# A fused attention and mixture-of-experts kernel: opening written out flat with routing first, three weight chunks per attention batch, one-hot matrices in column pairs

## The diff under test

The attention's loop splits three chunks per batch instead of two, so 18 chunks are done when it ends. Each batch's third chunk goes into the slot of its first, and is split as the batch's last step on ScalarE and on VectorE. The opening's loops are written out: VectorE makes the first choice ahead of the last attention product, the second choice before the first tile's low parts, and the places before the second's; TensorE's ranks product comes ahead of the first down product. ScalarE starts the first tile's SiLU without waiting for the last attention output. The list products come one tile earlier. The one-hot matrices are laid out as pairs of columns, so that the comparisons read and write steps of one element, and the matmul reads every second element. GpSimd does one gather beforehand whose result is overwritten, and takes more of the loads.

```diff
@@ -44,7 +44,8 @@
 CHUNK = 1024
 CE = 4
 NCH = (E + 1) * CE
-CH_OPEN = NCH - 2 * N1
+CH_ATT = 24
+CH_POOL = 32
 WARM = 44
 SLOT = 2.0 ** -12
...
@@ -169,11 +170,12 @@
         cx = carve([NG + 1, E], f16)
         iota_e, iota_m = carve([NG, E], f32), carve([2, 16], f32)
         br2s = carve([E], f32)
+        spot = carve([NG, E], f32)
         assert at[0] <= 8 * 2 * CHUNK
         at[0] = 8 * 2 * CHUNK
-        oh = carve([4 * TB, P + COLS], f16)
+        oh_r, oh_c = carve([2 * TB, P, 2], f16), carve([2 * TB, COLS, 2], f16)
         prow, pcol = carve([NG * 2], f16), carve([NG * 2], f16)
-        iota_p, iota_c = carve([P], f16), carve([COLS], f16)
+        iota_p, iota_c = carve([P, 2], f16), carve([COLS, 2], f16)
         tok = carve([NG * 2], f16)
         sm = carve([12, NG], f32)
...
@@ -446,24 +453,37 @@
             count(iota_e, [[0, NG], [1, E]])
             count(iota_m, [[-P, 2], [TILE, 16]], base=P)
             count(iota_h, [[0, 1]], by_partition=1)
-            count(iota_p, [[1, P]])
-            count(iota_c, [[1, COLS]])
+            count(iota_p, [[1, P], [0, 2]])
+            count(iota_c, [[1, COLS], [0, 2]])
             count(tok[:, 0:NG], [[SEQ, NB // 2], [1, TB], [0, 2]], base=-(ROWS // 2), by_partition=TB)
             count(tok[:, NG:2 * NG], [[SEQ, NB // 2], [1, TB], [0, 2]], base=1, by_partition=TB).then_inc(consts_up, 1)
             pool.wait_ge(consts_up, 3)
             second = tok.rearrange("p (g s) -> p g s", s=2)[:, :, 1]
             pool.tensor_scalar(second, second, SLOT, None, ALU.mult).then_inc(consts_up, 1)

-            with pool.Fori(0, CH_OPEN // 2) as g:
+            with pool.Fori(0, CH_ATT // 2) as g:
                 for q in range(2):
                     pool.wait_ge(w_lo, g * 2 + q + 1)
                     pool.dma_start(stage[:, q, :],
                                    wts[ds(g * 2 + q, 1)].rearrange("a p n -> (a p) n")).then_inc(w_in[q], 16)

+            for r in range(2):
+                pool.wait_ge(rows_st[r], (NB // 2 + 1) * 16)
+            pool.memset(idxc[:, 0, :], 0).then_inc(warm_d, 1)
+            pool.wait_ge(warm_d, 1)
+            pool.indirect_dma_start(out=b2b[:, E, :].bitcast(f16), out_offset=None, in_=rows_d[:, :],
+                                    in_offset=bass.IndirectOffsetOnAxis(ap=idxc[:, 0, 0:1], axis=0)).then_inc(warm_in, 16)
+            pool.wait_ge(warm_in, 16)
+
             pool.wait_ge(n_d, NB * 4 + 4)
             pool.dma_start(b2b[:, :, :].rearrange("p e c -> p (e c)"),
                            b2.to_broadcast([P, (E + 1) * C])).then_inc(b2_in, 16)
             pool.dma_start(bob, bo.to_broadcast([P, C])).then_inc(b2_in, 16)
+
+
+            for c in range(CH_ATT, CH_POOL):
+                pool.wait_ge(w_lo, c + 1)
+                pool.dma_start(stage[:, c % 2, :], wts[c]).then_inc(w_in[c % 2], 16)

             pool.wait_ge(list_d, 1)
...
@@ -609,8 +629,15 @@
                     ins = A(kvo[:, 0, h, 0:C + 1], bank[KO_B[h]][:, 0:C + 1], ACT.Copy, scale=S_KV / (S_KX * S_VO))
                 ins.then_inc(ko_hi, 1)

-            def chunk(b, i):
-                split_hi(i % 2, b + (1 + i // 2), chunk_of(b * 2 + i, 0))
+            def chunk(g, q, i):
+                split_hi((q + i) % 2, g * 3 + (1 + (3 * q + i) // 2), chunk_of(g * 6 + (q * 3 + i), 0))
+
+            def chunk_hi(*cs):
+                for c in cs:
+                    if c < CH_POOL:
+                        split_hi(c % 2, c // 2 + 1, chunk_of(c, 0))
...
@@ -620,12 +647,13 @@
                 kvo_hi(b)
                 k_part(b + 1, 1)
                 x_hi(b + 2, q, g + 1)
-                chunk(b, 0)
+                chunk(g, q, 0)
                 xT_hi(b + 2, q, g + 1)
                 xT_lo(b + 2, q)
-                chunk(b, 1)
+                chunk(g, q, 1)
                 q_part(b + 1, 0)
                 q_part(b + 1, 1)
+                chunk(g, q, 2)

             act.preload_act_table(ACT.Sqrt)
...
@@ -660,18 +688,15 @@
             k_part(b + 1, 0)
             kvo_hi(b)
             k_part(b + 1, 1)
-            chunk(b, 0)
-            chunk(b, 1)
+            chunk_hi(18, 19)
             for h in range(2):
                 q_part(b + 1, h)
             b = NB - 1
             kxT_hi(b)
-            chunk(b - 1, 2)
+            chunk_hi(20)
             kvo_hi(b)
-            chunk(b, 1)
-            chunk(b, 2)
+            chunk_hi(21)
             act.preload_act_table(ACT.Silu)
-            chunk(b, 3)


...
-            opening_chunks(0)
             silus(2, 0, 0)
-            opening_chunks(1)
-            with act.Fori(1, N1 // 2 - 1) as g:
-                for q in range(2):
-                    opening(g, q)
+            for u in range(2):
+                act.wait_ge(base_st[u], NB // 2 * 16)
+            act.wait_ge(route_d, 1)
+            chunk_hi(24, 25)
+            silus(3, 1, 0)
+            chunk_hi(26, 27)
+            silus(4, 0, 0)
+            chunk_hi(28, 29)
+            silus(5, 1, 0)
+            chunk_hi(30, 31)
+            silus(6, 0, 0)
             act.wait_ge(tab_ps, 5)
-            opening_chunks(N1 - 2)
-            silus(N1 - 1, 1, 0)
-            opening_chunks(N1 - 1)
+            chunk_hi(32)
+            silus(7, 1, 0)
+            chunk_hi(33, 34, 35)
             act.wait_ge(et_d, 1)

...
@@ -774,9 +798,13 @@
                 V.scalar_tensor_tensor(out=lo, in0=stage[:, q, :], scalar=S_W, in1=hi,
                                        op0=ALU.mult, op1=ALU.subtract).then_inc(w_lo, 1)

-            def chunk(b, i):
-                c = b * 2 + i
-                split_lo(c + 2, i % 2, chunk_of(c, 0), chunk_of(c, 1))
+            def chunk(g, q, i):
+                c = g * 6 + (q * 3 + i)
+                split_lo(c + 2, (q + i) % 2, chunk_of(c, 0), chunk_of(c, 1))
...
@@ -944,18 +973,10 @@
             k_part(b + 1, 1)
             logits(b + 1)
             attend(b, 0, b // 2)
-            chunk(b, 0)
-            chunk(b, 1)
+            chunk_lo(18, 19)
             for h in range(2):
                 q_part(b + 1, h)
-            b = NB - 1
-            kxT_lo(b)
-            chunk(b - 1, 2)
-            kvo_lo(b)
-            chunk(b, 1)
-            attend(b, 1, b // 2, LAST_B)
-            chunk(b, 2)
-            chunk(b, 3)
+            kxT_lo(NB - 1)


...
-                return r.rearrange("p (a n) -> p a n", a=1).to_broadcast([P, 4 * TB, n])
+                return r.rearrange("p (a n) b -> p a n b", a=1).to_broadcast([P, 2 * TB, n, 2])

             def pairs(v, m, n):
-                return v[:, ds(m * (4 * TB), 4 * TB)].rearrange("p (k a) -> p k a", a=1).to_broadcast([P, 4 * TB, n])
+                return v[:, ds(m * (4 * TB), 4 * TB)].rearrange("p (k a b) -> p k a b", a=1, b=2).to_broadcast([P, 2 * TB, n, 2])

             def columns_equal(m):
                 dve.wait_ge(tab_ps, m + 1)
-                V.tensor_tensor(oh[:, :, P:], ramp(iota_c, COLS), pairs(pcol, m, COLS), ALU.is_equal).then_inc(eq_d, 1)
+                V.tensor_tensor(oh_c, ramp(iota_c, COLS), pairs(pcol, m, COLS), ALU.is_equal).then_inc(eq_d, 1)

             def columns_rows(m):
                 dve.wait_ge(eq_d, m + 1)
-                V.tensor_tensor(oh[:, :, P:], oh[:, :, P:], pairs(tok, m, COLS), ALU.mult).then_inc(oh_d, 1)
+                V.tensor_tensor(oh_c, oh_c, pairs(tok, m, COLS), ALU.mult).then_inc(oh_d, 1)

             def partitions_equal(m):
-                V.tensor_tensor(oh[:, :, 0:P], ramp(iota_p, P), pairs(prow, m, P), ALU.is_equal).then_inc(oh_d, 1)
+                V.tensor_tensor(oh_r, ramp(iota_p, P), pairs(prow, m, P), ALU.is_equal).then_inc(oh_d, 1)

...
+                q = J % 2
+                dve.wait_ge(bs_in[q], J // 2 * 16 + 16)
+                dve.wait_ge(y_st[q], J // 2 * 16 + 16)
                 y_rows(J, q, base_o[:, q, :].rearrange("p (h c) -> p h c", h=2))

-            def opening(g, q, m, last=False):
-
-                J = g * 2 + q
-                h_parts(J + 1, 1 - q)
+            def one_hots(m):
+
                 columns_equal(m)
-                chunks(J)
                 columns_rows(m)
-                if last:
-                    partitions_equal(m)
-                shared_out(J, q, g)
-                if not last:
-                    partitions_equal(m)
+                partitions_equal(m)

             def list_rows():
...
@@ -1133,34 +1147,53 @@
                 V.scalar_tensor_tensor(out=dst_i[:, :], in0=row, scalar=float(ROWS // 2 - 1), in1=place,
                                        op0=ALU.add, op1=ALU.add).then_inc(list_d, 1)

+            first_choice()
+            kvo_lo(NB - 1)
+            chunk_lo(20, 21)
+            attend(NB - 1, 1, NB // 2 - 1, LAST_B)
+            second_choice()
             h_parts(0, 0)
-            for i in (4, 5):
-                chunk(b, i)
-            choices()
-            h_parts(1, 1)
-            gates()
-            shared_out(0, 0, 0)
-            chunks(0)
-            h_parts(2, 0)
```

(179 more changed lines are left out.)

## The program it belongs to

```python
def reference(x, W_qkv, W_out, b_out, Wr1, br1, Wr2, br2, Ws1, bs1, Ws2, bs2, We1, be1, We2, be2):
    # x: (8, 512, 256) float32; 8 experts, hidden 1024, the best 2 per token
    xn = layernorm(x)
    return x + attention(xn) + ffn(xn)

def attention(x):
    q, k, v = split(einsum('bnd,ed->bne', x, W_qkv), 3)
    q = relu(q) + 1e-6
    k = relu(k) + 1e-6
    kv = einsum('bnd,bne->bde', k, v)
    z = 1.0 / (einsum('bnd,bd->bn', q, k.sum(axis=1)) + 1e-6)
    return einsum('bne,fe->bnf', einsum('bnd,bde,bn->bne', q, kv, z), W_out) + b_out

def ffn(x):
    xf = x.reshape(-1, 256)
    gates = softmax(relu(xf @ Wr1 + br1) @ Wr2 + br2)
    tg, ti = top_k(gates, 2)
    tg = softmax(tg / 2)
    out = silu(xf @ Ws1 + bs1) @ Ws2 + bs2            # the shared expert
    for e in range(8):
        h = silu(xf @ We1[e] + be1[e]) @ We2[e] + be2[e]
        out = out + sum(tg * (ti == e))[:, None] * h
    return out
```

## Where the time went without the edit

| what | before |
|---|---|
| time, median of 3 (lowest to highest) | 720.36 us (719.64 to 723.13) |
| the profiled execution's own time, and its span | 721.28 us, 719.2 us |
| TensorE busy (matmul) | 691.7 us, 96% |
| VectorE, ScalarE busy | 380.9 us (53%), 397.2 us (55%) |
| TensorE busy in 55 to 75 us, 75 to 95 us (attention's loop) | 19.95 of 20 us, 20.00 of 20 us |
| VectorE busy in 50 to 70 us, ScalarE | 17.10 of 20 us, 15.05 of 20 us |
| one batch of the loop, from one first-chunk low part (85.75 us) to the next (101.71 us) | 15.96 us |
| high part of a chunk, ScalarE L557, mean of one | 1056 ns |
| low part of a chunk, VectorE L774, mean of one | 1218 ns |
| layernorm statistics of a batch, VectorE L784 | 1.40 us |
| second start of `kxT_hi` in this window, ScalarE L603 | 105.74 us |
| one-hot passes, VectorE L1051, L1055, L1058, mean of one (4 of each) | 1335, 1333, 2284 ns |
| TensorE busy and granted clock, 184 to 222 us | 34.85 of 38 us, 0.96 |
| TensorE busy and granted clock, 222 to 234 us | 7.46 of 12 us, 0.87 |
| 48 down products after a wait of 2.80 us, and elsewhere | 7.08 us, 5.40 us |

### Profiler output for the unedited kernel

The page is one execution under the profiler, slowest core; times in us unless marked ns, Lnnn a source line. Parts: engine busy times, 40 slices in busy tenths (PEclk is TensorE's granted clock), DMA queues, the critical chain, the costliest instruction groups (busy, mean ns, idle before and its releaser), DMA issues.

```text
span 719.2 us, 19928 instructions
## 1 busy us (share of the span) xinstructions
PE 691.7 (96%) x6436; PEld 599.4 (83%) x6437; DVE 380.9 (53%) x743; ACT 397.2 (55%) x823; POOL 212.4 (30%) x313
## 2 busy tenths in 40 slices
PE   6999999989897899999999999999999999999996
PEld 5777777778786788888888888888888888888885
DVE  6788887668999433323332332333233222248787
ACT  4777767577764364554554455455445544555541
POOL 3000000010000535445444544544445344121110
PEclk9999999999999899999999999999999999999998
DMA  8467765484455533323222222322323123348764
GB/s 267 150 220 229 257 211 207 170 260 132 160 175 176 169 75 76 77 66 80 76 70 80 78 76 66 80 78 68 80 73 81 46 68 68 99 141 268 237 201 146
DMA packets 75303, 95.96 MB, mean 133 GB/s; under 512 B 43936, under 2 KB 52256, under 8 KB 75136
## 3 DMA queue, kind: packets, MB, share of 16 engines
q1 hardware_dynamic: 62784, 55.57, 26.1%
q0 software_dynamic: 12480, 39.86, 17.9%
HBM read 57.91 MB, written 28.18 MB: 120 GB/s over the span
## 4 chain that ended last, share of the span: by engine, by line
PE 80%; DVE 10%; DMA 5%; ACT 2%; issue 2%; SPq 0%; DVEq 0%; POOLq 0%; ACTq 0%
PE bank L1436 32%; PE bank L1401 30%; DMA weight_stage<-in_wts 3%; PE bank L1412 3%; PE bank L1289 3%; PE bank L1330 2%; DVE expert_weights L774 2%; PE bank L1307 2%; PE bank L1281 2%; PE bank L1269 1%; PE bank L1319 1%; ACT expert_weights L557 1%; PE bank L1275 1%; DMA router_w_f<-in_wr 1%; DVE weight_stage L1200 1%
## 5 line engine op out<-in xcount | busy, mean ns | idle before, releaser
L1436 PE MATMUL bank<-expert_weights,hidden_parts 128*128 (+1 forms) x2472 | 280.5, 274 | 3.0 <-DVE hidden_parts L1065 2.8
L684 ACT ACTIVATE hidden<-bank,b_columns 128x256 f32<-128x256 f32 x384 | 160.7, 473 | 205.0 <-PE bank L1401 202.2
L1436 PEld LDWEIGHTS bank<-expert_weights,hidden_parts 128*128 128x128 f16 x2472 | 241.6, 98 | 33.5 <-DVE hidden_parts L1065 3.1
L1401 PE MATMUL bank<-tile_rows_T,expert_weights 128*128 128x256 f16 x2304 | 262.9, 275 | 5.7 <-ACT hidden L684 3.0
L1401 PEld LDWEIGHTS bank<-tile_rows_T,expert_weights 128*128 (+1 forms) x2304 | 226.5, 99 | 34.0 <-issue 6.4
L1065 DVE SCALAR_TENSOR_TENSOR hidden_parts<-hidden,hidden_parts 128x512 f16<-128x512 f32 x192 | 127.3, 689 | 165.5 <-ACT hidden_parts L689 161.5
L689 ACT ACTIVATE hidden_parts<-hidden 128x512 f16<-128x512 f32 x192 | 115.8, 631 | 0.0
L495 POOL DMA_INDIRECT expert_out_scratch<-y_rows,scatter_rows x64 | 72.4, 1131 | 53.7 <-POOL scatter_rows L491 53.7
L479 POOL DMA_INDIRECT tile_rows<-rows_scratch,gather_rows x64 | 66.3, 1036 | 38.7 <-POOL gather_rows L474 27.0
L1087 DVE SCALAR_TENSOR_TENSOR y_rows<-bank,b_rows 128x512 f32<-128x512 f32 x32 | 22.1, 691 | 84.2 <-PE bank L1436 81.6
L557 ACT ACTIVATE expert_weights<-weight_stage 128x1024 f32 (+1 forms) x38 | 39.8, 1056 | 27.7 <-DMA weight_stage<-in_wts 18.7
(11 more groups left out here) (179 smaller groups left out, 519.7 us busy)
## 6 DMA issues: line engine op xcount, KB each, us to landing
weight_stage<-in_wts POOLq DMA_DIRECT2D x20, 512.0 KB, 4.8
weight_stage<-in_wts SPq DMA_DIRECT2D x16, 512.0 KB, 4.3
expert_weights<-in_x SPq DMA_DIRECT2D x15, 512.0 KB, 5.5
rows_scratch<-normed_parts SPq DMA_DIRECT2D x8, 512.0 KB, 2.9
rows_T_scratch<-normed_T SPq DMA_DIRECT2D x8, 512.0 KB, 6.2
base_scratch<-expert_weights SPq DMA_DIRECT2D x8, 512.0 KB, 4.4
tile_rows_T<-rows_T_scratch SPq DMA_DIRECT2D x16, 256.0 KB, 4.4
weight_stage<-base_scratch SPq DMA_DIRECT2D x16, 256.0 KB, 3.9
```

Source lines behind the costliest of these rows:

```text
L684: ins = A(hb[:, k, i * TILE:(i + 1) * TILE], bank[UP_B[k]][:, i * TILE:(i + 1) * TILE], ACT.Silu, bias=b1s[:, ds(eb + (2 * k + i), 1)], sc ...
L1401: ins = mm(bank[UP_B[k]][:, i * TILE:(i + 1) * TILE], Wt[:, ds(e4 + c, 1), a, col:col + P].rearrange("p a n -> p (a n)"), xt[:, q, 2 * m + ...
L1436: ins = mm(bank[Y_B[q]][:, h * C:(h + 1) * C], hs[:, q, a, i, h * P:(h + 1) * P], Wt[:, ds(e4 + (2 + i // 4), 1), m, i % 4 * C:(i % 4 + 1) ...
```

## On the chip

The edit cost 1.9% of the run time.

| what | before | after |
|---|---|---|
| time, median (lowest to highest) | 720.0 us (718.52 to 723.13) | 734.73 us (732.72 to 735.48) |
| ratio to before, 95% interval | | 1.0191 (1.0166 to 1.0215) |
| span of the profiled execution | 719.2 us | 730.9 us |
| TensorE busy, mean granted clock | 691.7 us, 0.99 | 696.6 us, 0.985 |
| TensorE busy and clock, 75 to 95 us (loop) | 20.00 us, 1.00 | 16.41 us, 0.91 |

The last three rows are the whole change: the loop takes 29.5 us more, the opening 16.1 us less, the rest 1.6 us less, together about +11.7 us on the span. The median over the executions rose by 14.7 us; the profiled execution of the changed kernel was the fastest of its four (732.72 us).

A forecast was written before the change was run, and what follows sets the result against it. The prediction took TensorE to bound the kernel, with VectorE the limit in and around the opening. Opening -16, loop +27 and lowered clock +3 us summed to +14 us, 734 us, between 720 and 745 us.

The forecast's parts named there:

- The loop's price: Attention's loop: period goes from 15.96 to about 20.5 us, six third chunks cost about 27 us, lowered clock 3 us more.
- lowered clock: Attention's loop: the repeated standstill of TensorE should lower its clock now and then, costing 3 us more.
- 5.2 us for a load: Attention's loop: the third chunk's load, issued at 87.60 us, lands 5.2 us later, at 92.8 us.
- The delay renews itself: Attention's loop: the next batch's first chunk is split only after the attention the late product feeds; period about 20.5 us.
- What the opening gives back: Opening: nearly all of 13.2 us of TensorE's waits and some 3 us of lowered clock come back, about -16 us.
- waits of 13.2 us: Opening: TensorE's waits for one-hots, SiLU, hidden parts and first gathered tile, 4.9, 3.0, 2.8 and 2.5 us, nearly all recovered.
- low clock: Opening: some 3 us come back with the waits; 48 down products took 7.08 us after one, 5.40 us elsewhere.
- faster one-hot passes: Opening, VectorE: the one-hots may halve their 19.8 us, helping to give back nearly all of TensorE's waits there.
- The strongest way to the other side: Attention's loop: sooner load or enough engine slack, each batch loses under 2 us; about 712 us; chance of faster 0.12.

## Review

### Why the prediction was right

**The main cause.** The kernel became 14.7 us slower because the batches of the attention's loop take longer, one of them 20.54 us where it took 15.96 us, six times over. The third weight chunk of a batch is loaded into the slot of the first. That slot is free only after the batch's attention output (103.16 us in the trace). ScalarE starts on the loaded chunk at 107.90 us, and both ScalarE and VectorE split it ahead of the next batch's kxT parts (the high and low halves of a product that the attention needs). TensorE waits for these parts: 19.3 us in six waits. With a third slot (the place of a weight chunk that is written only after the loop), and work, bytes and order the same, the wait fell to 2.3 us and the kernel took 710.45 us instead of 734.73 us. So 24.3 us hang on the slot alone; neither the amount of splitting nor the memory traffic explains them.

**The loop's price, about 30 us.** The prediction summed it as six times 4.6 us by which the product that needs the kxT parts starts late, about 27 us, plus 3 us of lowered clock. The attention's stretch grew by 29.5 us. The sum was right, its two terms were not, and that their errors cancelled was luck. TensorE stood still 19.2 us more in the stretch (20.8 instead of 1.6 us), not 27 us: the prediction took 5.2 us for a load, the median of the old loop, and the six loads of a third chunk took 4.2 us on average (3.69 to 5.07 us). And TensorE was busy 10.4 us longer (111.0 instead of 100.6 us) for the same matmuls, 914 and 913 in the traces, at a mean granted clock of 0.92 instead of 1.00; this is the clock's price, where 3 us were forecast. In one batch it looks like this: after a standstill of 3.16 us the granted clock was 0.63 in the stretch of the next 24 products, between its two levels of 1.2 GHz (0.5) and 2.4 GHz (1.00), and they took 2.74 and 1.8 us instead of 1.47 and 1.47 us, about 1.6 us more. With idle matmuls added that fill most of five of the six standstills, the products took 1.49 us again, and the kernel took 730.83 us, 3.9 us less.

**"The delay renews itself."** This step decided the result, and it was right. A single late load would have cost 4.6 us once. Here the late product feeds the attention, after which the slot for the next late load comes free, so the loss comes back each batch. The trace shows starts of the waiting product 20.3 to 21.1 us apart, but for the last (19.6 us), where they were 15.7 to 15.9 us apart before. In the Trainium skill, "Perfetto Trace Analysis", section "Optimization Strategy", consistent bubbles on the engine that should be saturated can mean that there is not enough room in SBUF or PSUM, the on-chip memories, for the next tile to be allocated. The trace agrees: the six gaps of 19.3 us shrank to 2.3 us with one more buffer of 4 KB per partition.

**What the opening gives back, 16 us.** The prediction counted waits of 13.2 us (for one-hots, SiLU, hidden parts and the first gathered tile) and 3 us of low clock. The four waits are gone, and the stretch from the last attention product to the first expert tile went from 106.0 to 89.9 us: TensorE stood still 12.1 us less (a new wait of 1.3 us came in), and was busy 4.0 us less for the same matmuls (866 and 867 in the traces). The first 96 products of the expert tiles took 10.64 instead of 12.22 us besides, so the clock gave back 5.6 us, not 3. This size holds for the one profiled execution. In the profiles of four variants of the changed kernel that keep this order of the opening, the stretch took 92.5 to 92.9 us, 13.1 to 13.5 us less than before: TensorE waited 2.2 to 2.7 us for rows of the shared expert instead of 1.3 us, and the 48 products behind that wait took 6.82 to 7.08 us instead of 5.42 us. If the changed kernel's other executions are like these, that accounts for most of the 3 us between the span's +11.7 us and the median's +14.7 us; no trace of them shows it.

The prediction also counted on faster one-hot passes, and this reason was wrong. The passes did fall from 1335, 1333 and 2284 ns to 744, 750 and 1218 ns. But with the old layout in the new opening the kernel took 734.36 us against 734.73 us; its stretch took 92.5 us, no more than in the kernel with the third slot and the new layout, and VectorE's idle time before the hidden parts absorbed the slower passes. So the gain lies in the rest of the change: the order of the opening, the six splits that left it, the earlier SiLU, and GpSimd's loads and early gather. I did not run these apart.

**The strongest way to the other side** was that each batch loses under 2 us, for about 712 us. It did not happen here, but it is what the third slot makes of the kernel: about 0.65 us lost per batch, 710.45 us.

**What a looser fix brings.** With the same two slots and each split one place earlier, the kernel took 719.19 us, no faster than before the change beyond the noise. The wait did not vanish, it moved to the low part of kvo, the result of the product that used to wait (8.7 us in six waits, of which the last, 1.5 us, was there before the change), since the load of the next batch's first chunk still waited for a split behind the attention.

### What to carry to other kernels

Before adding a load to a loop, write down which instruction frees its buffer and which instruction stands behind its consumer in that engine's program. If the path from one to the other passes through the loop's own result, as here, the load's latency can be paid every turn, though VectorE, the engine that did the late work, was busy only 13.7 of 20 us (75 to 95 us). Try another buffer before moving the work: here the buffer gave back 24.3 us and the better place 15.5 us. Count the clock with the wait: here 10.4 us of slower products came with 19.2 us of standstill. A pass made faster on an engine that then waits gave nothing.

### What the runs showed of the hardware

Short standstills are dear through the clock. After 3.16 us without a matmul the granted clock in the next 4.3 us averaged 0.63, between the levels of 1.2 and 2.4 GHz (0.5 and 1.00), and the first 12 products took 2.74 us instead of 1.47 us; after standstills of 0.3 to 0.75 us (in the kernel with a third slot) they took 1.48 or 1.49 us. In the same kernel 48 products behind a standstill of 2.24 us took 7.08 us instead of 5.40 us.

A comparison of float16 values over 128x2048 elements took 2284 ns with operands repeated by a step of zero, and 1218 ns with pairs at steps of one. The Trainium skill, "VectorE: DVE Perf Modes", section "What auto-detection actually checks", states that the engine takes two elements per cycle if every tensor is 16-bit with a step of one; the measured ratio of 0.53 agrees. On TensorE's side, 16 list products that read every second element took 0.74 us against 0.70 us.
